# One store of a transposed activation tile, issued from ScalarE's DMA queue instead of GpSimd's

## The edit

The store of the transposed tile to n1scr is issued from ScalarE's queue instead of GpSimd's. Buffers, dependencies and the order of the program are as they were.

```diff
             P.emit("ACT", lambda q: q.activation(
                 N1S[:, 1024:2048], pt6[:], AF.Copy, bias=0.0, scale=1.0),
                 reads=["pt6"], writes=["n1st"])
-            P.dma("POOL", "n1store",
+            P.dma("ACT", "n1store",
                   d_n1scr.rearrange("(c t p) n -> t p c n", c=DC, p=128)
                   [t, :, :, :],
                   N1S[:, 1024:2048].rearrange("p (c n) -> p c n", c=8),
```

## The computation

```python
def act_quant(x):
    scale = 127.0 / jnp.clip(jnp.max(jnp.abs(x), axis=-1, keepdims=True), 1e-05)
    return jnp.clip(jnp.round(x * scale), -128.0, 127.0) / scale
def weight_quant(w):
    scale = 1.0 / jnp.clip(jnp.mean(jnp.abs(w)), 1e-05)
    return jnp.clip(jnp.round(w * scale), -1.0, 1.0) / scale
def bitlinear(x, w, b):
    return jnp.einsum('bsd,fd->bsf', act_quant(rmsnorm(x)), weight_quant(w)) + b
...
x = _layernorm(x + attention(x, Wq, Wk, Wv, Wg, Wo))
h = gelu(bitlinear(x, w1, b1))          # 1024 -> 4096
x = _layernorm(x + bitlinear(h, w2, b2)) # 4096 -> 1024
```

## Where the time went without the edit

| | |
|---|---|
| median of 3 runs | 3467.79 us (3464.49 to 3472.17) |
| the profiled execution, its own time | 3476.27 us |
| its span, slowest core (core 4) | 3474.7 us |
| spans of the other cores | 3442.5 to 3465.9 us |
| busy: PE / DVE / ACT / POOL | 37% / 43% / 22% / 6% |
| stage 4 in the span | about 1400 to 2115 us |

### Profiler output for the unedited kernel

The page is one execution under the profiler, slowest core; times in us unless marked ns, Lnnn a source line. Parts: engine busy times, 40 slices in busy tenths (PEclk is TensorE's granted clock), DMA queues, the critical chain, the costliest instruction groups (busy, mean ns, idle before and its releaser), DMA issues.

```text
span 3474.7 us, 24458 instructions; the slowest of 8 cores (3442.5 to 3474.7 us)
## 1 busy us (share of the span) xinstructions
PE 1296.7 (37%) x5750; PEld 593.8 (17%) x5750; DVE 1489.3 (43%) x3096; ACT 778.8 (22%) x1696; POOL 209.1 (6%) x280
## 2 busy tenths in 40 slices
PE   4655455445445532111111102333444444444432
PEld 1222122222122211000000000112212122211211
DVE  0144334434433443344444445554444444444444
ACT  1100243443344332000000001222222222222221
POOL 0000101110110110011111110000000000000000
PEclk9766655555555555555555555666667676766766
DMA  5211302211220220422222221000000000000000
GB/s 80 37 37 37 61 5 71 71 40 36 71 57 20 71 90 7 104 79 79 79 79 79 79 76 43 12 12 13 12 13 12 13 12 12 13 12 13 12 9 12
DMA packets 120862, 145.10 MB, mean 42 GB/s; under 512 B 73232, under 2 KB 89744, under 8 KB 119568
## 3 DMA queue, kind: packets, MB, share of 16 engines
q0 software_dynamic: 37184, 65.81, 8.4%
q1 hardware_dynamic: 60880, 65.13, 6.1%
q10 hardware_dynamic: 22656, 12.59, 1.4%
HBM read 129.61 MB, written 29.36 MB: 46 GB/s over the span
## 4 chain that ended last, share of the span: by engine, by line
DVE 32%; PE 30%; DMA 12%; ACT 12%; issue 12%; DVEq 1%; ACTq 1%; POOL 0%; POOLq 0%; SPq 0%
PE ps L823 7%; PE ps L920 6%; DMA lneg<-w1t 3%; DMA lneg<-w2t 3%; PE ps L388 3%; PE ps L392 2%; PE ps L275 2%; DVE u1b L894 2%; DVE wsl L898 2%; DVE remz L886 2%; ACT remz L849 2%; DVE wsl L890 2%; DVE wmp L359 2%; PE ps L259 2%; DVE sct L845 2%
## 5 line engine op out<-in xcount | busy, mean ns | idle before, releaser
L904 PE MATMUL pt<-c_iden,wsl 128*128 128x128 bf16 x512 | 62.2, 307 | 809.4 <-DVE wsl L898 800.0
L571 DVE SCALAR_TENSOR_TENSOR ssb<-ps,ssb 128x128 f32<-128x128 f32 x288 | 83.8, 291 | 431.8 <-ACT ostg L552 388.9
L823 PE MATMUL ps<-bigb,wsl 128*128 128x512 bf16 x1024 | 245.8, 405 | 29.1 <-DMA wsl<-n1scr 29.1
L700 PE MATMUL ps<-wsl 128*128 128x512 bf16 x256 | 88.6, 522 | 406.2 <-DVE remz L713 381.8
L539 PE MATMUL ps<-amsk,biga 64*128 64x64 bf16 x256 | 52.8, 206 | 472.0 <-ACT sbf L534 311.4
L920 PE MATMUL ps<-biga,wsl 128*128 128x512 bf16 x1024 | 225.2, 381 | 1.3 <-ACT wsl L909 1.3
L830 DVE SCALAR_TENSOR_TENSOR lneg<-ps,scp,cuml 128x512 f32<-128x512 f32 x128 | 96.1, 751 | 251.9 <-ACT lneg L836 129.7
L904 PEld LDWEIGHTS pt<-c_iden,wsl 128*128 128x128 bf16 x512 | 50.8, 140 | 824.4 <-issue 824.4
L909 ACT ACTIVATE wsl<-pt 128x1024 bf16<-128x1024 bf16 x64 | 65.6, 1024 | 487.5 <-PE pt L904 479.9
L673 DVE TENSOR_SCALAR wsl<-lneg,scp 128x512 bf16<-128x512 f32 x128 | 62.1, 485 | 256.8 <-DMA lneg<-w1t 131.7
L508 ACT ACTIVATE khts<-pt,sct 64x128 bf16<-64x128 bf16 x288 | 103.8, 360 | 156.8 <-PE ps L515 59.4
(11 more groups left out here) (162 smaller groups left out, 2865.2 us busy)
## 6 DMA issues: line engine op xcount, KB each, us to landing
lneg<-w1t POOLq DMA_DIRECT2D x64, 256.0 KB, 3.2
lneg<-w2t POOLq DMA_DIRECT2D x64, 256.0 KB, 3.1
qscr<-biga SPq DMA_DIRECT2D x32, 256.0 KB, 2.3
lneg<-w1t SPq DMA_DIRECT2D x4, 2048.0 KB, 8.0
cuml<-w1t SPq DMA_DIRECT2D x4, 2048.0 KB, 8.5
lneg<-w2t SPq DMA_DIRECT2D x4, 2048.0 KB, 7.9
cuml<-w2t SPq DMA_DIRECT2D x4, 2048.0 KB, 8.5
u1b<-xtm SPq DMA_DIRECT2D x16, 512.0 KB, 3.6
```

Of the source, the lines that this page charges most:

```text
L571: q.scalar_tensor_tensor(ssb[:, nxt * 128:nxt * 128 + 128], psO[:, 64:192], 1.0, ssb[:, cur * 128:cur * 128 + 128], ALU.bypass, ALU.add),
L700: mms.append(lambda q, h8=h8, half=half, otile=otile: q.matmul(ps[half][:, 0:512], otile[:, h8 * 128:(h8 + 1) * 128], WO[:, h8 * 1024 + ha ...
L823: mms = [(lambda q, c=c, s=s, bank=bank, n1a=n1a: q.matmul(ps[bank][:, 0:512], n1a[:, c * 128:(c + 1) * 128], t1q[:, c * 4096 + s * 512:c ...
L904: trs = [(lambda q, cb=bb * 8 + kk, kk=kk, pv=pv: q.transpose(pv[:, kk * 128:(kk + 1) * 128], N2TM[:, cb * 128:(cb + 1) * 128], c_iden[:]) ...
```

## Measured

Faster: a run takes 3.1% less time than it did.

The changed kernel takes 3354.19 us (median of 8 runs, 3346.72 to 3367.59) against 3465.45 us before (8 runs): ratio 0.9685, 95% interval 0.9666 to 0.9704. That is 109 us faster by the ratio; the two medians lie 111 us apart. The profiled execution of the changed kernel has a span of 3352.3 us on its slowest core, core 4 again.

A forecast was written before the change was run, and what follows sets the result against it. Stage 4 was taken as one serial chain through VectorE, sixteen times over, at 43.5 us per tile. The gain, 15 x (8.69 - 0.7) + 3 = 123 us, took 3468 to 3345 us, range 3325 to 3380.

The forecast's parts named there:

- The first two loads in time: Stage 4: GpSimd, free after the yscr store, issues both first loads about 10 us early; VectorE's 8.69 us idle goes.
- The milder way out: Stage 4: the early loads are issued late while VectorE is busy, halving the gain, about 3405 us.
- ScalarE pays nothing: Stage 4: ScalarE has nothing to do until the next tile, so issuing the store there costs nothing.
- The store beside the later loads: Stage 4: the store now runs beside the second pair of loads, costing an estimated 0.7 us per tile.
- The sum: Whole kernel: 15 x (8.69 - 0.7) + 3 = 123 us gained, from 3468 to 3345 us.
- the gain per tile: Stage 4, 15 tiles: 8.69 us of VectorE idle time removed, less 0.7 us for the store beside loads.
- The first tile: Stage 4, first tile: gains only about 3 us, because its first load also waits for the rounding's buffer.
- The strongest way to the other side: Stage 4: the store's 256-byte pieces delay later loads and ScalarE over 8.69 us per tile; about 3485 us; slower 0.02.

## Review

### Why the prediction was right

**The main cause is the order of one queue.** GpSimd's queue held each tile's store, which waits for TensorE's transpose and ScalarE's eviction, ahead of eight weight loads (one for each of the tile's eight jobs, in which VectorE turns a piece of the weights to ternary values). The first two of these needed nothing of the tile: in the changed kernel they go out 10 us before the tile's rounding ends. VectorE, the engine that sets the pace of the stage, therefore stood idle for 8.40 us per tile (mean of 16 on the slowest core) until the first piece landed. With the store on ScalarE's queue this wait is 0.27 us, and it is zero in all tiles but the first; the kernel took 3354.19 us instead of 3465.45. Two runs show that order is the cause and not the engine. With the store left on GpSimd's queue but put behind all eight loads the kernel took 3341.44 us against 3460.13 before. With the store on ScalarE's queue but the first load made to wait for the eviction it took 3447.26 us.

That a DMA's wait is served on the queue that issues it, with all behind it held up, is seen in the row of the store before the change: GpSimd idle for 13.23 us until the eviction, and the two loads issued 0.9 us later. The Trainium skill has the first half of this in "DMA: Bandwidth & Descriptors", "Anatomy of one DMA — SWDGE (gpsimd) path": a semaphore wait happens on the issuing sequencer before dispatch. The trace agrees, with those 13.23 us.

**The rule that speaks for a small effect.** The Trainium skill, "DMA: Bandwidth & Descriptors", "Issuing engines are not separate DMA queues", has it that issuing from several engines saves only the sequencer's time to start a DMA, usually small. The start was 0.91 us here, 14.6 us for 16 stores. The run with the store on ScalarE's queue and the first load made to wait was 13 us faster than the kernel before, close to that. The measured 109 us do not agree with the rule as it stands: the other 96 us or so came from the waiting in front of the start.

**The first two loads in time: right.** The forecast was that GpSimd is free behind its store to yscr and so issues both loads about 10 us before VectorE ends the rounding. In the trace after they go out at 1711.46 us, right behind that store, and VectorE begins with the first at 1721.79, 10.33 us later. The milder way out that the forecast named, early loads issued late while VectorE is busy, did not happen.

**ScalarE pays nothing: right.** It issues the store in 0.37 us, and its next instruction follows 18.07 us after the eviction, when VectorE releases it. Its busy time, which does not count the issuing of DMAs, is 778.8 us before and 778.7 after.

**The store beside the later loads, forecast to cost 0.7 us per tile: right in size, on a thin basis.** Over the eight cores VectorE's waits ahead of jobs 2 to 8 of a tile grew from 7.47 to 8.34 us per tile, 0.9 us, and 0.7 of it stands ahead of job 4. In one tile of the changed kernel the load of job 4, issued 0.72 us after the store, landed after 4.4 us; the same load landed after 3.3 us in a tile of the run with the store behind all eight loads. In that run the waits were 7.49 us again. So the store in this place costs about 0.8 us per tile, which is also the 12 us between the two kernels' times divided by 16. Whether it does so by sharing the DMA engines or by its many small packets stays open. The forecast took its 0.7 us from the 4.74 us in which the first load behind the store landed before the change, against 3.3 for later ones. That comparison was not a clean one: the 4.74 us belong to one of two loads issued back to back, and such a pair, issued behind the yscr store, took 4.2 us in a tile of the changed kernel without the n1scr store. That the size came out is in part luck.

**The sum: a little high.** 15 tiles at 8.69 - 0.7 = 8.0 us and 3 us for the first gave 123 us; measured were 109 us by the ratio. The term that was mis-sized is the gain per tile. The 8.69 us were those of one tile on the slowest core. The mean on that core was 8.40 us, and over all eight cores the wait fell by 8.0 us (from 8.24 to 0.26). With the 0.9 us that the later waits grew by, 7.1 us are left, and the pitch from tile to tile fell by 43.24 - 36.03 = 7.2 us, or 108 us for 15 tiles. The first tile gave 4.3 us instead of 3 (its wait fell from 8.58 to 4.31 us), since its first load still waits for the rounding.

On average over the cores the stage, from the end of the first tile's rounding (L788) to the last weight job (L673), shrank from 674.6 to 559.8 us, 115 us, some 6 us more than the measured gain. Two things on record bear on that. The profiled execution of the kernel before took 3476.27 us, longer than all eight timed ones (at most 3472.17), so its stage may be long too. And the time is that of the slowest core: in the ten executions of the kernel before that were timed with the experiments the eight cores' spans had a mean of 3451.3 us and the slowest had 3458.8, in the four of the changed kernel 3339.4 and 3351.7. The mean core gained 112 us, the slowest only 107. Why the slowest now lies 12 us above the mean, where it lay 7.5, no run shows.

**The strongest way to the other side, small packets that hold up every load and ScalarE by more than 8.69 us per tile: did not happen.** The packets are there (see the last section), but they and all else that the store does beside the loads cost about 0.8 us per tile.

### What to carry to other kernels

For each queue that issues DMAs, look for one that waits on this step's work with transfers behind it that do not. The bracket of idle time at the waiting one shows the hold-up; the idle time of the bottleneck engine until the transfer behind it lands gives the price. Either another queue or a later place on the same queue takes the hold-up away. Here the later place was worth 12 us more; in that run VectorE no longer waited for the load that otherwise came right behind the store. Take the gain per step from the mean over all steps and cores, not from one tile of the slowest core.

### What the hardware showed that was not expected

The same 256 KB store is cut up differently by the two queues. Queue rows (packets, MB, share) of the kernel before:

```profile
q0 software_dynamic: 37184, 65.81, 8.4%
q1 hardware_dynamic: 60880, 65.13, 6.1%
q10 hardware_dynamic: 22656, 12.59, 1.4%
```

and after:

```profile
q0 software_dynamic: 35904, 61.62, 8.2%
q1 hardware_dynamic: 60880, 65.13, 6.3%
q10 hardware_dynamic: 39296, 16.79, 2.0%
```

Sixteen stores took 1,280 packets off GpSimd's queue and put 16,640 on ScalarE's: 80 packets per store against 1,040, the latter about 256 bytes each. The landing hardly changed, a median of 3.4 us before and of 3.6 in the DMA issues of the kernel after:

```profile
n1scr<-wsl ACTq DMA_DIRECT2D x16, 256.0 KB, 3.6
```

With the first load of each tile made to wait for the eviction, the store from the same queue landed in 2.6 us (median).

Loads issued together behind a store land late, whichever queue the store is on. Where two weight loads go out back to back, each landed after 4.7 to 4.8 us with the n1scr store ahead of them on GpSimd's queue (kernel before), after 5.0 to 5.1 us with the store on that queue but behind the tile's first two loads, after 4.3 to 4.4 us with the store issued 0.47 us earlier on ScalarE's queue (first load made to wait), and after 4.2 to 4.3 us (kernel after) or 4.5 to 4.6 us (store behind all eight loads) behind the yscr store. A load issued alone, with no store close ahead of it, landed after 3.0 to 3.4 us. These are single tiles. How much of the difference is the store's, and how much comes from the two loads going out together, no run separates.
